# Row softmax spread by a DMA, another order on VectorE, and a projection in plain fp32

## The edit

The projection's products of `hq` and `f` are made in plain fp32 from `hq`, `f` and `wqv`, and the hi and lo halves of these three are no longer built. The row softmax is normalised on VectorE (`batt_n`), a DMA copies it to all 128 partitions (`bb`), and VectorE forms `hc` from it and `eT` by two multiply-and-sum operations; the two small TensorE products that made `hc` are gone. On VectorE the gate weights of a group move from the end of one step to the next, behind `h`, and the top-two work now stands between `hc` and `wp`. `f` reads `bank_h` in place of `hq`. The expert weights are loaded in four pieces, in steps 0 to 2, in place of two before step 0.

```diff
@@ -137,14 +135,12 @@
         batt = sb("batt", [1, L])
         batt_sum = sb("batt_sum", [1, B])
         batt_rinv = sb("batt_rinv", [1, B])
-        batt_col = sb("batt_col", [L, B])
+        batt_n = [sb(f"batt_n{p}", [1, L]) for p in range(2)]
+        bb = [sb(f"bb{p}", [P, L]) for p in range(2)]
+        hc_junk = sb("hc_junk", [P, KD, L])
         hc = sb("hc", [P, B, KD])
         hq = sb("hq", [P, KD, L])
-        hq_hi = sb("hq_hi", [P, KD, L], F32R)
-        hq_lo = sb("hq_lo", [P, KD, L], F32R)
         f = sb("f", [P, KD, L])
-        f_hi = sb("f_hi", [P, KD, L], F32R)
-        f_lo = sb("f_lo", [P, KD, L], F32R)
         wp = sb("wp", [P, KD, D])
         x2 = [sb(f"x2_{p}", [L, D]) for p in range(XR)]
         xt = [sb(f"xt{p}", [P, D]) for p in range(TR)]
@@ -286,6 +275,11 @@
             def load_cT(b):
                 sp.dma_start(cT[b % 2][:, :, :], ctx_kv_t[b, :, :].rearrange("(k q) j -> q k j", q=P)).then_inc(s_cT[b % 2], 16)
 
+            def load_wexp(u):
+                for k in range(KD):
+                    sp.dma_start(wexp[:, k, 2 * u:2 * u + 2, :],
+                                 w_exp[2 * u:2 * u + 2, k * P:(k + 1) * P, :].rearrange("e q n -> q e n")).then_inc(s_wexp[u], 16)
+
             rows = out.rearrange("b l d -> (b l) d")
 
             def repack(b):
@@ -324,8 +318,6 @@
             load_cT(1)
             sp.dma_start(wqv[:, :, :], w_qv.rearrange("(k q) n -> q k n", q=P)).then_inc(s_wqv, 16)
             load_c(1)
-            for k in range(KD):
-                sp.dma_start(wexp[:, k, :, :], w_exp[:, k * P:(k + 1) * P, :].rearrange("e q n -> q e n")).then_inc(s_wexp, 16)
 
             for s in range(0, LAST + 1):
                 if has(s) and has(s + 2):
@@ -333,6 +325,12 @@
                     load_cT(s + 2)
                 if has(s - 1):
                     repack(s - 1)
+                if has(s):
+                    sp.wait_ge(s_batt_n, s + 1)
+                    wait(sp, s_hc, s - 1)
+                    sp.dma_start(bb[s % 2][:, :], batt_n[s % 2][0:1, :].unsqueeze(1).to_broadcast([1, P, L])).then_inc(s_bb[s % 2], 16)
+                for u in {0: (0,), 1: (1,), 2: (2, 3)}.get(s, ()):
+                    load_wexp(u)
                 slot(s, 0)
                 if has(s) and has(s + 4):
                     sp.wait_ge(s_e, s + 1)
@@ -391,18 +389,14 @@
                 if has(s - 1):
                     b = s - 1
                     if b == 0:
-                        pe.wait_ge(s_wqv_split, 2)
-                    pe.wait_ge(s_hq_hi, b + 1)
-                    pe.wait_ge(s_hq_lo, b + 1)
+                        pe.wait_ge(s_wqv, 16)
+                    pe.wait_ge(s_hq, b + 1)
                     wait(pe, s_x2, b)
                     for k in range(KD):
-                        split_product(bank_q[0:L, 0:D], (hq_hi[:, k, :], hq_lo[:, k, :]),
-                                      (wqv_hi[:, k, :], wqv_lo[:, k, :]), k == 0, False)
-                    pe.wait_ge(s_f_hi, b + 1)
-                    pe.wait_ge(s_f_lo, b + 1)
-                    for k in range(KD):
-                        split_product(bank_q[0:L, 0:D], (f_hi[:, k, :], f_lo[:, k, :]),
-                                      (wqv_hi[:, KD + k, :], wqv_lo[:, KD + k, :]), False, False)
+                        pe.matmul(bank_q[0:L, 0:D], hq[:, k, :], wqv[:, KD + k, :], start=k == 0, stop=False)
+                    pe.wait_ge(s_f, b + 1)
+                    for k in range(KD):
+                        pe.matmul(bank_q[0:L, 0:D], f[:, k, :], wqv[:, 2 * KD + k, :], start=False, stop=False)
                 slot(s, 0)
                 if has(s):
                     pe.wait_ge(s_a, s + 1)
@@ -412,7 +406,7 @@
                         mm = pe.transpose(bank_t[0:SP, i * L:(i + 1) * L], a_norm[:, i * SP:(i + 1) * SP], ident[0:L, 0:L])
                     mm.then_inc(s_aT_tr, 1)
                     pe.wait_ge(s_m, s + 1)
-                    wait(pe, s_hc, s)
+                    wait(pe, s_batt, s)
                     pe.transpose(bank_r[0:1, 0:L], m[:, s:s + 1], ident[0:L, 0:L]).then_inc(s_mT_tr, 1)
                 if has(s - 1):
                     b = s - 1
@@ -424,15 +418,12 @@
                 if has(s):
                     pe.wait_ge(s_aT, s + 1)
                     pe.wait_ge(s_c[s % 2], 16 * (s // 2 + 1))
-                    wait(pe, s_hq_hi, s)
+                    wait(pe, s_f, s)
                     for k in range(KD):
                         for i in range(CT):
                             mm = pe.matmul(bank_h[:, k * L:(k + 1) * L], c_in[s % 2][:, i, k * P:(k + 1) * P], aT[:, i, :],
                                            start=i == 0, stop=i == CT - 1)
                     mm.then_inc(s_av, 1)
-                    pe.wait_ge(s_batt_rinv, s + 1)
-                    pe.matmul(bank_r[0:L, M_COL:M_COL + 1], batt[0:1, :], batt_rinv[0:1, s:s + 1],
-                              start=True, stop=True).then_inc(s_col_mm, 1)
                 if t >= 0:
                     pe.wait_ge(s_h, t + 1)
                     pe.wait_ge(s_aT, min(s + 1, B))
@@ -449,12 +440,6 @@
                         mm = pe.transpose(bank_e[:, k * L:(k + 1) * L], e[b % 3][:, k * P:(k + 1) * P], ident[0:L, 0:L])
                     mm.then_inc(s_eT_tr, 1)
                 slot(s, 1)
-                if has(s):
-                    pe.wait_ge(s_col, s + 1)
-                    for k in range(KD):
-                        mm = pe.matmul(bank_r[:, HC_COL + k:HC_COL + k + 1], e[s % 3][:, k * P:(k + 1) * P],
-                                       batt_col[:, s:s + 1], start=True, stop=True)
-                    mm.then_inc(s_hc_mm, 1)
                 if t >= 0:
                     pe.wait_ge(s_hT, t + 1)
                     pe.wait_ge(s_exp, min(s + 1, B))
@@ -496,19 +481,14 @@
                     act.copy(aT[:, :, :], bank_t[0:SP, 0:CT * L].rearrange("q (t l) -> q t l", t=CT)).then_inc(s_aT, 1)
                 if has(s):
                     act.wait_ge(s_m_nmax, s + 1)
-                    wait(act, s_col_mm, s)
+                    wait(act, s_batt_n, s)
                     act.activation(batt[0:1, :], bank_r[0:1, 0:L], ACT.Exp, bias=m_nmax[0:1, s:s + 1],
                                    accum_out=batt_sum[0:1, s:s + 1]).then_inc(s_batt, 1)
                 slot(s, 0)
                 if has(s):
                     act.wait_ge(s_av, s + 1)
-                    wait(act, s_f, s)
-                    wait(act, s_hq_lo, s)
+                    wait(act, s_qv, s)
                     act.copy(hq[:, :, :], bank_h[:, 0:KD * L].rearrange("q (k l) -> q k l", k=KD)).then_inc(s_hq, 1)
-                    act.wait_ge(s_col_mm, s + 1)
-                    act.copy(batt_col[:, s:s + 1], bank_r[0:L, M_COL:M_COL + 1]).then_inc(s_col, 1)
-                    wait(act, s_qv, s)
-                    act.copy(hq_hi[:, :, :], bank_h[:, 0:KD * L].rearrange("q (k l) -> q k l", k=KD)).then_inc(s_hq_hi, 1)
                 if t >= 0:
                     act.wait_ge(s_hT_tr, t + 1)
                     wait(act, s_lg, t - 1)
@@ -536,7 +516,7 @@
                 if has(s + 2):
                     b = s + 2
                     act.wait_ge(s_shift1, b // 2 + 1)
-                    wait(act, s_hc_mm, b - 2)
+                    wait(act, s_eT_tr, b - 2)
                     wait(act, s_s1, b - 2)
                     act.activation(e[b % 3][:, :], x_in[b % 4][:, :], ACT.Identity, scale=rstd1[:, b:b + 1],
                                    bias=shift1[:, b:b + 1]).then_inc(s_e, 1)
@@ -546,7 +526,7 @@
                     act.activation(top_exp[:, 0:GROUPS[g], :], top_d[:, 0:GROUPS[g], :], ACT.Exp).then_inc(s_top_exp, 1)
                 slot(s, 3)
                 for u in wexp_splits.get(s, ()):
-                    act.wait_ge(s_wexp, 16 * KD)
+                    act.wait_ge(s_wexp[u], 16 * KD)
                     act.copy(wexp_hi[:, :, u * UW:(u + 1) * UW], unit_weights(u)).then_inc(s_wexp_hi, 1)
 
         @block.vector
@@ -639,6 +619,8 @@
                     wait(dve, s_hT_tr, t - 1)
                     dve.tensor_scalar(h[t % 2][:, :], xt[t % TR][:, :], mv2[:, t, 0:1], rstd2[:, t:t + 1],
                                       ALU.subtract, ALU.mult).then_inc(s_h, 1)
+                if s - 1 in group_end_steps:
+                    gate_weights(group_end_steps[s - 1])
                 if s % 2 == 0 and has(s + 2):
                     stats_pair(s + 2)
                 if has(s - 1):
@@ -653,6 +635,9 @@
                 if has(s):
                     dve.wait_ge(s_batt, s + 1)
                     dve.reciprocal(batt_rinv[0:1, s:s + 1], batt_sum[0:1, s:s + 1]).then_inc(s_batt_rinv, 1)
+                    dve.wait_ge(s_batt_rinv, s + 1)
+                    dve.tensor_scalar(batt_n[s % 2][0:1, :], batt[0:1, :], batt_rinv[0:1, s:s + 1], None,
+                                      ALU.mult).then_inc(s_batt_n, 1)
                 slot(s, 0)
                 if s % 2 == 0 and has(s + 2):
```

(70 more changed lines are left out.)

## What the kernel has to compute

```python
def xattn(encoder_hc, decoder_hq, w_sim, b_sim, W_qv, b_qv):
    w1, w2, w3 = (w_sim[:d], w_sim[d:2 * d], w_sim[2 * d:])
    Sim = (encoder_hc @ w1)[:, :, None] + (decoder_hq @ w2)[:, None, :] + jnp.einsum('bid,bjd->bij', encoder_hc * w3, decoder_hq) + b_sim[0]
    A = jax.nn.softmax(Sim, axis=2)
    hq_hat = jnp.einsum('bij,bjd->bid', A, decoder_hq)
    Batt = jax.nn.softmax(jnp.max(Sim, axis=2), axis=1)
    hc_bar = jnp.einsum('bi,bid->bd', Batt, encoder_hc)[:, None, :]
    hc_hat = jnp.broadcast_to(hc_bar, encoder_hc.shape)
    feats = jnp.concatenate([encoder_hc, hq_hat, encoder_hc * hq_hat, encoder_hc * hc_hat], axis=-1)
    return feats @ W_qv + b_qv

def ffn(x, Wg, We):
    gate = jax.nn.softmax(jnp.einsum('btd,de->bte', x, Wg), axis=-1)
    top_val, top_idx = jax.lax.top_k(gate, 2)
    top_w = top_val / (jnp.sum(top_val, axis=-1, keepdims=True) + 1e-09)
    x_sel = jnp.take_along_axis(jnp.einsum('btd,edm->btem', x, We), top_idx[..., None], axis=2)
    return jnp.sum(x_sel * top_w[..., None], axis=2)

x = x + jnp.tanh(g_xattn[0]) * xattn(layernorm(x), ctx, w_sim, b_sim, W_qv, b_qv)
x = x + jnp.tanh(g_ffn[0]) * ffn(layernorm(x), Wg, We)
```

## The kernel as it stood

| what | before |
|---|---|
| time, median of 3 runs | 453.1 us (452.92 to 454.03) |
| the profiled execution's own time, and its span | 454.66 us, 452.5 us |
| TensorE busy | 403.9 us (89%) |
| VectorE, ScalarE, GpSimd busy | 296.4, 214.9, 235.9 us |
| TensorE busy from 200 to 300 us | 95.8 us |
| mean granted TensorE clock | 0.981 |
| VectorE: f (L669), f_hi (L673), one wp operation (L687), mean | 805, 540, 781 ns |
| VectorE, once: wqv_hi (L712), wqv_lo (L714) | 682, 1225 ns |
| GpSimd: hq_lo (L730), mean | 738 ns |

### Profiler output for the unedited kernel

How to read it: one execution, slowest core, us unless ns; L and a number is a source line. 1 busy time by engine, 2 the same in 40 slices (tenths; PEclk the granted TensorE clock), 3 DMA queues, 4 the chain that set the end, 5 groups by cost and what they waited for, 6 DMA issues and landing times.

```text
span 452.5 us, 7657 instructions
## 1 busy us (share of the span) xinstructions
PE 403.9 (89%) x2248; PEld 329.4 (73%) x2248; DVE 296.4 (65%) x965; ACT 214.9 (47%) x628; POOL 235.9 (52%) x311
## 2 busy tenths in 40 slices
PE   3797699989989799899989999989988989989987
PEld 1576578768778688687777878877877868778865
DVE  1556686667857675757866676686865675855474
ACT  2444545525545545354554545544554536454421
POOL 1313335545746456474753576574734566546574
PEclk9998899969999989999999999999999999999999
DMA  6953222313322322233222332332222323100001
GB/s 164 306 173 100 79 76 78 93 66 102 100 69 88 101 66 82 88 101 97 71 89 77 93 90 80 98 101 74 93 79 65 103 79 90 56 24 24 22 14 35
DMA packets 30361, 39.48 MB, mean 87 GB/s; under 512 B 4080, under 2 KB 26320, under 8 KB 30320
## 3 DMA queue, kind: packets, MB, share of 16 engines
q1 hardware_dynamic: 30320, 38.98, 28.9%
HBM read 31.63 MB, written 3.67 MB: 78 GB/s over the span
## 4 chain that ended last, share of the span: by engine, by line
PE 52%; DVE 28%; ACT 8%; issue 7%; DMA 1%; POOL 1%; SPq 1%; DVEq 0%; ACTq 0%; POOLq 0%
PE bank_m L355 22%; PE bank_q L355 7%; PE bank_q L422 6%; DVE wp L687 6%; PE bank_s L389 6%; DVE x L648 3%; PE bank_t L412 3%; DVE f L669 2%; ACT o_act L481 2%; ACT a_norm L493 2%; PE bank_r L434 2%; DVE gate_w L613 2%; ACT batt L500 2%; PE bank_r L455 2%; DVE nmax L627 1%
## 5 line engine op out<-in xcount | busy, mean ns | idle before, releaser
L481 ACT ACTIVATE o_act<-bank_m,w 128x256 f32<-128x256 f32 x162 | 67.4, 466 | 63.8 <-PE bank_m L355 63.6
L355 PE MATMUL bank_m<-wexp_hi,hT_hi 128*128 128x512 f32 x224 | 93.9, 419 | 2.1 <-DVE xt L564 2.1
L355 PE MATMUL bank_m<-wexp_hi,hT_lo 128*128 128x512 f32 x224 | 88.7, 396 | 0.0
L355 PE MATMUL bank_m<-wexp_lo,hT_hi 128*128 128x512 f32 x224 | 88.3, 394 | 0.0
L389 PE MATMUL bank_s<-cT,qT 128*112 128x375 f32 x128 | 52.3, 534 | 16.1 <-DVE top_idx L694 12.8
L739 POOL TENSOR_TENSOR o_pair<-o_act 128x512 f32<-128x512 f32 x27 | 34.7, 1285 | 40.2 <-ACT o_act L481 40.2
L430 PEld LDWEIGHTS bank_h<-aT,c_in 125*128 125x128 f32 x384 | 50.3, 200 | 2.9 <-ACT aT L496 0.8
L730 POOL TENSOR_TENSOR hq_lo<-hq,hq_hi 128x224 fp32r<-128x224 f32 x32 | 23.6, 738 | 55.3 <-ACT hq_hi L511 55.3
L430 PE MATMUL bank_h<-aT,c_in 125*128 125x112 f32 x384 | 50.2, 283 | 0.3 <-ACT aT L496 0.3
L355 PEld LDWEIGHTS bank_m<-wexp_lo,hT_hi 128*128 128x128 f32 x224 | 42.2, 189 | 10.2
L489 ACT ACTIVATE a_exp<-bank_s,nmax 112x375 f32<-112x375 f32 x32 | 18.4, 575 | 65.5 <-DVE nmax L627 65.5
(11 more groups left out here) (92 smaller groups left out, 884.9 us busy)
## 6 DMA issues: line engine op xcount, KB each, us to landing
cT<-in_ctx_t SPq DMA_DIRECT2D x32, 375.0 KB, 3.1
c_in<-in_ctx SPq DMA_DIRECT2D x32, 375.0 KB
x_in<-in_x SPq DMA_DIRECT2D x32, 112.0 KB, 2.3
out_x<-xt SPq DMA_DIRECT2D x28, 128.0 KB, 3.0
wexp<-in_L_ffn_We SPq DMA_DIRECT2D x2, 1024.0 KB, 13.8
wqv<-in_L_xattn_W_qv SPq DMA_DIRECT2D x1, 1024.0 KB, 7.7
xt<-x SPq DMA_DIRECT2D x8, 112.0 KB, 2.2
xt<-x SPq DMA_DIRECT2D x8, 96.0 KB, 2.1
```

The source lines that it names most:

```text
L355: mm = pe.matmul(dst, lhs[a], rhs[b], start=first and n == 0, stop=last and n == 2)
L481: ins = act.activation(o_act[t % 2][:, 2 * (u - 1) + j, :], bank_m[n % 2][:, j * D:(j + 1) * D], ACT.Copy, scale=w8[:, t, 2 * u + j:2 * u ...
```

## Forecast, written ahead of the run

The prediction took TensorE to bound the kernel, busy 89% of the span. Gains of 20 us (waits on VectorE), 5 us (TensorE work) and 2 us (start) summed to 27 us, so 426 us, range 415 to 441 us.

## Measured

Slower: a run takes 4.8% more time than it did.

The kernel after takes 475.46 us (median of 4 runs, 471.68 to 476.56) against 453.01 us before (median of 4 runs, 452.9 to 454.03). The ratio is 1.0476, with a 95% interval of 1.0416 to 1.0535: slower by 22 us. The profiled execution has a span of 473.5 us and a mean granted TensorE clock of 0.952 (before 0.981).

The account below looks back on a forecast made before the run.

Parts of the forecast that it names:

- must land before VectorE's dot product: Copy of the row softmax: needed before VectorE's dot product, its result by TensorE only a step later; no time given.
- the strongest way to the other side: VectorE stands before the copied row over 1 us a step, gate weights delay residual sums, plain product adds 11 us: 465 us; slower 0.08.
- the new order: On VectorE, gate weights moved and indices read before the combined weights: 20 of TensorE's 30 us of waits gained.
- the 17.4 us of softmax wait: TensorE's 12 waits at the step boundary: most should go once gate weights (1.24 us) leave the chain before the row maximum.
- The plain projection: On TensorE, eight plain fp32 passes in 1.76 us replace 12 passes in 1.41 us: 0.35 us more a step.
- VectorE's and GpSimd's splitting work: Splitting work on these two engines in the steps goes, but off the path; no gain counted.
- The small products gone from TensorE: Column and pooling products, 0.35 + 0.34 us a step, go; net 0.34 us, some 5 us in 32 steps if half hides.
- The weight split at the start: Weight split of 1.9 us on the chain at the kernel's start goes: 2 us gained.

## Looking back

### Why the prediction was wrong

It forecast 426 us, faster; the kernel took 475.46 us against 453.01 us, slower by 4.8%.

**The main cause.** In every step the copy of the row softmax from one partition to all 128 takes 4.0 us from issue to landing, and VectorE stands in front of it for 2.3 us of those (73.3 us over 32 steps). VectorE's top-two work is next on its list and frees the score bank for TensorE, whose wait there grew from 12.8 to 39.9 us; TensorE's idle time as a whole grew from 48.6 to 75.1 us. With only the pooled row back on TensorE and all else of the change kept, the kernel took 436.9 us; with the copy kept but its source read partition by partition, so that it landed in 1.9 us (which leaves the true pooled row out), it took 422.6 us. So the length of this one transfer, ahead of VectorE's urgent work, is the cause.

**The step that failed.** The prediction wrote that the copy "must land before VectorE's dot product; TensorE needs its result only a step later", and counted this as if it cost nothing. That is true of the result and false of the engine: VectorE's fixed order puts everything behind the copy as late as the copy, and one of those things is needed by TensorE in the same step. No landing time was put into the sum at all. The profile before has row moves inside the chip of 96 to 112 KB that land in 2.1 to 2.2 us, and the copy of 56 KB took 4.0 us, so that even these would have been too short by half. The prediction named VectorE standing before the copied row as the strongest way to the other side, and priced it, together with late gate weights and the plain product, at 465 us for over 1 us of standing a step; VectorE stood 2.3 us, and the kernel took 475.5 us. The chance of 0.08 for a slower kernel was far too small for a new wait of a length that nobody had put into the sum.

**The other terms.** With the copy that lands in 1.9 us the kernel took 422.6 us, inside the forecast range of 415 to 441 us. That the rest of the sum fits there is in part luck, as its terms were off in both directions:

- Of the 30 us of TensorE's waits on VectorE 20 were to go by the new order. With the pooled row back on TensorE they fell from 30.2 to 9.0 + 1.9 = 10.9 us, so by 19.3 us, which looks like the forecast. But the plain projection alone, with VectorE's order as before, already brought them down to 13.1 + 7.5 = 20.6 us. That leaves 9.7 us to the order, `f` and the loads together, about half of what was forecast for the order. Most of the 17.4 us of softmax wait was to go, and 8.4 did in all.
- The plain projection was to cost TensorE 1.76 us a step against 1.41 us; it takes 1.72 us. Taken alone it did not slow the kernel, though, but made it 449.7 us, faster by 1.0%: VectorE's and GpSimd's splitting work went, and TensorE's idle time fell by 10.9 us. The prediction had called that work off the path and gave it nothing in the sum.
- The small products gone from TensorE (0.69 us a step), less the 0.35 us of the plain product, were to leave 0.34 us a step, and the prediction took half of this, 5 us; had half of the small products themselves been hidden, nothing would have been left. With a copy of 1.9 us the kernel is 14.3 us faster than with these products on TensorE (422.6 and 436.9 us), and TensorE's busy time is 402.6 - 377.9 = 24.7 us shorter, near the 0.69 x 32 = 22 us of both products in full. So this part was worth more than forecast, once the row is there in time.
- The weight split at the start was to give 2 us. The first residual sum begins at 27.75 us before and at 27.18 us after: 0.6 us. In place of the split the chain now holds scores of 2.84 us ahead of the first projection, which takes 1.71 + 1.57 us where it took 2.80 us before.

As a sum along the runs, with the kernel before at 453.8 us in their comparisons: plain projection -4.1 us (449.7), then VectorE's order, `f` from the PSUM bank and the loads in pieces -12.8 us (436.9), then the copy in place of the two small products +38.5 us (475.5). The order, `f` and the loads were not taken apart.

**What the lower clock adds.** The granted clock fell from 0.981 to 0.952, and was 0.996 without the copy and 0.991 with the copy that lands sooner. Its two levels are 1.2 and 2.4 GHz, and a figure between is a mean over both. The lowest stretch is one in which TensorE stood much: 0.76 from 40 to 60 us, where it was busy for 12.62 of 20 us. Before it was 0.91 there, with 14.60 us busy. The same 1928 instructions took 20.5 us more of TensorE's time than with the sooner copy, beside 33.7 us more idle time. The Trainium skill, "TensorE: Matmul & The Clock Gate", section "HAM oscillation — how this bites in real kernels", describes a matmul kernel whose repeated waits for DMA let the clock drop to its lower level each time; the rows here agree in kind, with the smaller share that 0.952 shows. That the idle time causes the drop was not tested by itself.

**What a copy of this size would cost by its bytes.** The Trainium skill, "DMA: Bandwidth & Descriptors", section "Anatomy of one DMA — SWDGE (gpsimd) path", gives a DMA of that path about 2.0 us fixed and then its bytes at 436 GB/s; the estimate from this page of the Trainium skill is 2.1 us for 56 KB. The copy read partition by partition agrees (1.9 us, from the SyncE queue), the copy read from one partition does not (4.0 us), and the measurement decides. The Trainium skill, "DMA: Bandwidth & Descriptors", section "Rules for kernel authors", advises to issue a DMA early and to wait for it late: moving the wait behind the top two, with nothing else changed, gave 452.0 us in place of 475.5 us, which agrees.

### What to carry to other kernels

Price a DMA inside a step by its landing time, less the time until the engine that waits for it gets there. Everything behind the wait on that engine's list is late by the difference, whoever needs it, so ask of each item who waits for it. Moving such a wait behind the most urgent work helps, but the delay goes on to the next item: it brought back 23 of the 38 us here, while TensorE's softmax wait grew from 16.3 to 40.5 us. When a change has several parts, price the wait that is new before the work that is saved: here the other parts saved 17 us together and the one new wait cost 38 us.

### What the runs showed of the hardware

- A copy of 56 KB inside the chip from one partition, read 128 times, landed in 3.7 to 4.2 us; with the same bytes and the same destination, read partition by partition, in 1.8 to 3.1 us (medians 4.0 and 1.9 us). Both moved 128 packets of 448 bytes, with a mean of 136 and 25 ns a packet; from the first packet's start to the last one's end it took 2.4 and 0.33 us (medians). By these numbers the estimate of the rate from one partition is 57344 bytes in 2.4 us, 24 GB/s. Whether the single partition or the repeated reading does it was not separated.
- Four passes of plain fp32, 112 rows by 256 columns, took 0.86 to 0.88 us, twelve passes of the split product 1.41 us. The split form is one and a half times the passes of the plain form in 0.82 of its time (1.41 / 1.72).
- VectorE's `f` (128 x 224, fp32) took 805 ns before, 674 ns when GpSimd's low halves of the projection were gone (GpSimd busy 185.2 in place of 235.9 us), and 385 ns when one input also came from PSUM (GpSimd busy 185.2 us). The Trainium skill, "SBUF — State Buffer", section "Who interferes with whom", says that a VectorE instruction with two SBUF inputs competes with GpSimd's reads and that one with at most one such input, outside the two-port modes, does not; the three figures agree, though no run here stopped GpSimd alone.
